# Full-array projections and small constant matmuls on TensorE in the first normalisation

## The chip, the cores and the metric

The kernel runs on one core of one Trainium2 chip. The metric is the device time of one execution in microseconds (us). The kernel before takes 1950.81 us in the median of three runs (1948.31 to 1952.43).

## What is computed

The input is x with shape (4, 64, 56, 56). Cut to what matters:

```python
x = x + conv(_gn(x))                    # a position-dependent 7x7 convolution
t = _to_tokens(x)                       # (4, 3136, 64)
t = t + attn(_ln_t(t))                  # this stage begins where the change is
t = t + experts(_ln_t(t))
x = _from_tokens(t, x)

def attn(x):                            # x: layer-normed tokens
    wa, wb, wc = att_w[:F], att_w[F:2*F], att_w[2*F:]
    scores = (x @ wa)[:, :, None] + (x @ wb)[:, None, :] + (x * wc) @ x^T
    attn = softmax(scores, axis=2) @ x
    ...                                 # three gates on x and attn
```

The attention's queries are therefore a projection of the normalised tokens: x times wc (and wa for the last row), plus a bias from wb.

## The kernel before

One core does three stages in turn: the convolution (to about 627 us of the span), the attention (to about 1409 us), and gates with experts. Each engine has its own program; they meet at semaphores. The change is in `attention`, whose text is printed below with the line numbers of the profile.

The four images lie in two pairs t (tile `xhat[:, t, :]` has image 2t on partitions 0 to 63 and image 2t+1 on 64 to 127). The 3136 tokens of an image are 7 blocks of 448 columns (`CH`), or 25 tiles of up to 128 tokens, in 7 groups (`NG`) of four tiles.

**First normalisation (pair 0).** TensorE runs `turn(0, g)` for g = 0 to 6 (four 128x128 float32 matmuls with `centre`, line 1033) and, two groups behind, `turn_back(0, g)` (four transposes, line 1046). Between them ScalarE copies and squares (`turn_out`, lines 1232 and 1236), VectorE takes the variance (1295, 1296), GpSimd the root (1002), VectorE scales (`normalize`, 1302), ScalarE copies the turned-back group out twice (`turn_back_out`, 1243 and 1245), and VectorE makes the low half (`lower`, 1309). Each engine's order is fixed by its loop. When the last `lower` is done, SyncE moves the key halves of images 0 and 1 into `front` (`stack(0)`, lines 942 to 947: six transfers an image).

**Projections.** `project(0, k, bank)` makes the queries of image 0 for the 7 blocks k. Each is two float32 matmuls with the same 64 rows of `xhat` and the same 64x64 `proj`, one into partitions 0 to 63 of the bank and one into 64 to 127 (line 1053). ScalarE writes `vh` (1188), VectorE the rest `vl` (1275). The attention's loop begins when all seven `vh` are there (`vh_done`) and the keys of image 0 have landed (`spread[0]`).

**The attention's loop.** It has steps i = 0 to 28, each of 13 slots s. In a step TensorE computes rough scores (line 1072, 64 rows, float16; 32 in step 0 and 28 in the others), whose row maxima VectorE takes (line 1362) out of a ring of three banks; the scores of the block before (1090), which ScalarE turns into exponentials (1215); and their sums (1111). Late in each step one transpose of the maxima (1172) sends a row by way of VectorE (`mrow`) and SyncE into `vl`, and the next image's block is projected (1053, up to image 3). Step 0 has no scores yet: its slots carry the second pair's `turn(1, s)` and `turn_back(1, s - 3)`. VectorE does `variance(1, g)` after every third maximum there. In step 1 VectorE does the low half of the second pair in one instruction (1315), and ScalarE its high half (1250).

Of the kernel before, what the change touches and what calls it, by code (L numbers as in the profile page):

```python
# [14 lines left out]
ALU = mybir.AluOpType  # L15
# [4 lines left out]
B, C, H, W = 4, 64, 56, 56  # L20
# [672 lines left out]
def columns_of(k):  # L693

    return slice(k * CH, (k + 1) * CH) if isinstance(k, int) else bass.ds(k * CH, CH)
# [10 lines left out]
def attention(nc, tok, tres, xa, xhat, xT, xs, vh, vl, wa, attn, early_added, last_in, t1_dram, in_t, rden_dram):  # L706
# [12 lines left out]
    with ExitStack() as ctx:  # L719
        def sb(name, shape, dt=F32):  # L720
            return ctx.enter_context(nc.sbuf_tensor(name, shape, dt))
# [23 lines left out]
        mpart = sb("at_mpart", [TT, NT, PARTS])  # L745
        mtop = sb("at_mtop", [TT, QT])
        mrow = sb("at_mrow", [QT, TT], F16)
        proj = sb("at_proj", [128, C])
        ones_row = sb("at_ones_row", [2, STRETCH], F16)
        vbias = sb("at_vbias", [128, 1])  # L750
        rden = sb("at_rden", [128, CH])
# [13 lines left out]
        ps_s = psum("at_ps_s", [128, 2, 2, BANK])  # L765
# [47 lines left out]
        def mat(name, i=0, n=128):  # L813
            a = TOK_COLS[name][0] + i * n
            return tok[:, a:a + n]

        def vec(name):
            a = TOK_COLS["tvec"][0] + TVEC[name]
            return tok[:, a:a + 1]
# [98 lines left out]
        with nc.Block() as block:  # L918
# [101 lines left out]

            @block.tensor
            def _(pe):
                def turn(t, g):

                    if g == 0:
                        pe.wait_ge(early_added, t + 1)
                    if g == (PIX - CH) // (GROUP * TT):
                        pe.wait_ge(added, t + 1)
                    if g >= 2:
                        pe.wait_ge(turned_out, t * NG + g - 1)  # L1030
                    for n in group_tiles(g):
                        w = tile_tokens(n)
                        ins = pe.matmul(turn_bank(t, g)[0:w, (n % GROUP) * 128:(n % GROUP) * 128 + 128],
                                        tres[:, t, n * TT:n * TT + w], mat("centre"), start=True, stop=True)
                    ins.then_inc(turned, 1)

                def turn_back(t, g):

                    pe.wait_ge(normed, t * NG + g + 1)
                    if g >= 2 and t == 0:  # L1040
                        pe.wait_ge(split, g - 1)
                    elif g >= 2:
                        pe.wait_ge(back_out, t * NG + g - 1)
                    for n in group_tiles(g):
                        w = tile_tokens(n)
                        ins = pe.transpose(back_bank(t, g)[:, (n % GROUP) * TT:(n % GROUP) * TT + w],
                                           xT[0:w, t, n, :], mat("ident")[0:w, 0:w])
                    ins.then_inc(back, 1)

                def project(b, k, bank):  # L1050
                    image = slice(64 * (b % 2), 64 * (b % 2) + 64)
                    for copy in range(2):
                        ins = pe.matmul(bank[64 * copy:64 * copy + 64, :], proj[image, :], xhat[image, b // 2, columns_of(k)],
                                        start=True, stop=True, tile_position=(64 * (b % 2), 64 * copy))
                    ins.then_inc(v_done, 1)

                def rough_scores(b, q, i, j):

# [59 lines left out]
                for g in range(NG + 2):  # L1118
                    if g < NG:
                        turn(0, g)  # L1120
                    if g >= 2:
                        turn_back(0, g - 2)
                pe.wait_ge(ready, 1)
                pe.wait_ge(proj_set, 1)
                pe.wait_ge(back_out, NG)
                for k in range(NCH):
                    if k >= 4:
# [4 lines left out]
                def body(b, q, i, par):  # L1132
                    m, k = before(b, q, 1)
                    late = before(b, q, 2)[0]
                    attend = i > 0
                    places = rough_places(b, q)

                    def rough(place):
                        for j in places.get(place, ()):
                            rough_scores(b, q, i, j)  # L1140

                    if i == 1:
                        pe.wait_ge(back_out, PAIRS * NG)
                    if b < B and q == 0:
                        pe.wait_ge(spread[b], SPREAD)
                    for s in range(SL):
                        if attend and s >= LAG + 1 and s % 2 == 1:
                            for back in range(s - LAG - 1, s - LAG + 1):
                                for a in range(2):
                                    sums(m, i - 1, back, a)  # L1150
                        elif attend and s == 1 and i > 1:
                            for back in range(SL - LAG - 1, SL):
                                for a in range(2):
                                    sums(late, i - 2, back, a)
                        rough((s, 0))
                        for part in range(2):
                            if attend:
                                if s == 0 and part == 0:
                                    pe.wait_ge(top_in, 32 * (i + b))
                                scores(m, k, i - 1, 1 - par, s, part)  # L1160
                            rough((s, part + 1))
                        if not attend:
                            if s == 0:
                                pe.wait_ge(vl_done, NCH)
                            if s < NG:
                                turn(1, s)
                            if 0 <= s - BACK_AFTER < NG:
                                turn_back(1, s - BACK_AFTER)
                        if b < B and s == turn_at(q):
                            count = len(top_tiles(q))  # L1170
                            pe.wait_ge(top_done, i + 1)
                            pe.transpose(ps_m[0:count, TURN_BANK, 0:TT], mtop[:, 0:count],
                                         mat("ident")).then_inc(top_turned, 1)
                        if s == turn_at(q) and b < B - 1:
                            pe.wait_ge(rough_max, b * MAXIMA + rough_range(b, q).stop)
                            project(b + 1, q, ps_m[:, PROJECT_BANK, 0:CH])
# [88 lines left out]
            def _(v):  # L1265
                n = [0]

                def link(ins):
                    n[0] += 1
                    ins.then_inc(chain, 1)  # L1270
                    v.wait_ge(chain, n[0])
# [55 lines left out]
                    link(v.memset(xT[LAST:128, t, NT - 1, :], 0.0))  # L1327
                v.memset(prob_last[:, :], 0.0).then_inc(prob_zero, 1)
                v.memset(mpart[64:128, NT - 1, :], 0.0)
                link(v.tensor_scalar(proj[:, :], mat("drop")[:, 0:C], vec("wc"), None, ALU.mult))  # L1330
                v.tensor_copy(proj[:, C - 1:C], vec("wa")).then_inc(proj_set, 1)
                v.wait_ge(folded, 1)
                v.tensor_copy(wa[:, :], ps_s[:, 0, 0, 0:3 * C])
                v.tensor_copy(vbias[:, :], ps_s[:, 0, 1, 0:1]).then_inc(ready, 1)
# [952 lines left out]
```

## Time and profile before

| what | us |
|---|---|
| median of 3 runs | 1950.81 |
| the profiled execution, its own time | 1950.62 |
| span of its instructions | 1948.7 |
| TensorE busy | 1691.5 |
| VectorE busy | 1200.2 |
| ScalarE busy | 1176.5 |
| GpSimd busy | 696.9 |

The profile's page gives busy time by engine, the span in 40 slices of 48.7 us with TensorE's granted clock in tenths, the waits and the costliest groups. The trace behind it gives single instructions. PE is TensorE's matmul, PEld its weight load, DVE is VectorE, ACT ScalarE, POOL GpSimd, SP SyncE. One float32 matmul of the program shows as two PE instructions of the trace (14 projections as 28); a transpose and a float16 matmul as one.

### The profile page before, as it was taken

The numbers are of one execution on the slowest core, as the hardware profiler recorded it, in microseconds if no ns is written. First come the engines' busy times: TensorE is split into PE (matmuls) and PEld (weight loads), VectorE is DVE, ScalarE is ACT, GpSimd is POOL, SyncE is SP. The second block draws the span as 40 slices with busy tenths as digits, with TensorE's granted clock in tenths as the row PEclk, the third lists the DMA queues.
The fourth block names the chain that finished last, engine by engine and source line by source line (L and its number), as shares of the span: only waits on it lengthen the run. The fifth ranks groups of instructions, "written<-read, shape, count | busy, mean of one in ns | idle before, by whom it ended". The sixth has DMA issues, their size and how long they took to land. (4 is left out here: it accounts for less than half of the span.)

```text
span 1948.7 us, 33831 instructions
## 1 busy us (share of the span) xinstructions
PE 1691.5 (87%) x13143; PEld 622.7 (32%) x13143; DVE 1200.2 (62%) x1798; ACT 1176.5 (60%) x1605; POOL 696.9 (36%) x401
## 2 busy tenths in 40 slices
PE   4468778778765789999999999999897999999998
PEld 1011111111112434443433443344353334433333
DVE  3139999999985666666666666566265435453333
ACT  2799989989942445444444454444464556565664
POOL 0798978978856310000000000000130214332222
PEclk9799999999987689999999999999987999999999
DMA  2121211211221210000000000100121000010000
GB/s 98 82 101 48 84 37 48 84 44 41 84 95 70 87 34 16 16 15 15 16 16 13 14 15 16 46 15 16 22 79 32 8 5 8 8 41 8 8 10 9
DMA packets 27712, 73.27 MB, mean 38 GB/s; under 512 B 6968, under 2 KB 16184, under 8 KB 26160
## 3 DMA queue, kind: packets, MB, share of 16 engines
q1 hardware_dynamic: 27424, 70.31, 11.3%
q8 instruction: 100, 1.64, 0.4%
q10 hardware_dynamic: 144, 0.96, 0.1%
q14 instruction: 44, 0.36, 0.1%
HBM read 47.84 MB, written 13.62 MB: 32 GB/s over the span
## 5 line engine op out<-in xcount | busy, mean ns | idle before, releaser
L1362 DVE TENSOR_REDUCE at_mpart<-at_ps_m 128x1 f32<-128x384 f32 (+3 forms) x800 | 396.1, 556 | 167.8 <-PE at_ps_m L1072 167.3
L1215 ACT ACTIVATE at_prob<-at_ps_s 128x896 f32<-128x896 f32 x336 | 305.0, 917 | 317.3 <-PE at_ps_s L1090 309.4
L411 POOL TENSOR_TENSOR cm_diff<-front 128x1792 f32<-128x1792 f32 x98 | 320.5, 3274 | 68.9 <-POOLq L113 38.8
L477 DVE TENSOR_TENSOR cm_prod<-cm_ps_ev,win 128x1792 f32<-128x1792 f32 x168 | 333.0, 2018 | 5.3 <-ACT cm_ps_ev L531 1.3
L1881 ACT ACTIVATE ge_hid<-ge_ps,ffn 128x448 f32<-128x448 f32 x448 | 249.7, 634 | 122.1 <-PE ge_ps L1748 122.1
L1111 PE MATMUL at_ps_a<-at_prob,win 128*64 128x448 f32 x1344 | 292.0, 555 | 0.0
L1090 PE MATMUL at_ps_s<-vh,front 64*128 64x448 f16 x1344 | 253.6, 353 | 13.8 <-ACT at_prob L1215 7.8
L1090 PE MATMUL at_ps_s<-vl,front 64*128 64x448 f16 x1344 | 253.1, 352 | 0.0
L642 PE MATMUL cm_ps_acc<-cm_prod,cst 128*32 128x504 f32 x1456 | 197.4, 616 | 60.2 <-DVE cm_prod L477 26.9
L1010 POOL TENSOR_TENSOR attn<-attn 64x448 f32<-64x448 f32 x28 | 31.6, 1127 | 502.1 <-DMA attn<-attn 502.1
L1725 PE MATMUL ge_ps<-ge_hid,ffn 128*64 128x448 f32 x896 | 194.1, 554 | 0.5 <-DVE ge_part L2059 0.4
L517 ACT ACTIVATE cm_hid<-cm_ps_hid,cst 128x1792 f32<-128x1792 f32 x98 | 171.0, 1744 | 0.0
L1072 PE MATMUL at_ps_m<-front,vh 64*128 64x384 f16 (+3 forms) x800 | 161.6, 341 | 10.5 <-DVE at_mpart L1362 9.2
L1748 PE MATMUL ge_ps<-attn,w1h 128*128 128x448 f16 (+1 forms) x448 | 160.5, 358 | 0.0
L1748 PE MATMUL ge_ps<-attn,w1l 128*128 128x448 f16 (+1 forms) x448 | 159.1, 355 | 0.0
L510 ACT ACTIVATE cm_diff<-cm_diff 128x1792 f32<-128x1792 f32 x98 | 147.8, 1508 | 13.7 <-POOL cm_diff L411 13.7
L2052 DVE COPY ge_wide<-ge_ps 128x448 f32<-128x448 f32 x112 | 69.9, 624 | 134.5 <-PE ge_ps L1738 134.1
L596 PE MATMUL cm_ps_hid<-cm_diff,cst 32*32 32x448 f32 x2744 | 102.5, 554 | 55.6 <-ACT cm_hid L517 37.8
L418 POOL TENSOR_TENSOR cm_lg<-cm_lg,cm_topb 128x448 f32<-128x448 f32 x98 | 112.2, 1151 | 48.0 <-DVE cm_topb L465 48.0
L2059 DVE SCALAR_TENSOR_TENSOR ge_part<-ge_ps,ffn,ge_wide 128x448 f32<-128x448 f32 x112 | 76.4, 682 | 77.2 <-PE ge_ps L1725 75.6
L1111 PEld LDWEIGHTS at_ps_a<-at_prob,win 128*64 128x64 f32 x1344 | 82.2, 137 | 124.9 <-issue 95.3
L2116 POOL TENSOR_TENSOR ge_total<-ge_part 128x448 f32<-128x448 f32 x28 | 32.0, 1144 | 245.7 <-DVE ge_part L2059 245.7
(228 smaller groups left out, 1964.2 us busy)
## 6 DMA issues: line engine op xcount, KB each, us to landing
win<-x_dram SPq DMA_DIRECT2D x28, 868.0 KB
at_rden<-rden_dram SPq DMA_DIRECT2D x28, 224.0 KB, 3.3
x_dram<-win SPq DMA_DIRECT2D x4, 962.0 KB
conv_out<-cm_cout SPq DMA_DIRECT2D x28, 112.0 KB, 3.9
win<-x SPq DMA_DIRECT2D x2, 1568.0 KB, 13.3
t_dram<-front SPq DMA_DIRECT2D x2, 1568.0 KB, 7.3
attn<-attn SPq DMA_DIRECT2D x28, 112.0 KB, 2.3
front<-t_dram SPq DMA_DIRECT2D x2, 1568.0 KB, 9.2
```

Source lines behind the costliest of these rows:

```text
L411: pool.tensor_tensor(diff[:, s % ND, 0:n, :].rearrange("p n (r c) -> p n r c", c=W), a.rearrange("p n (r c) -> p n r c", c=W), b, ALU.subt ...
L477: v.tensor_tensor(halves_of(s)[:, hs, :, 0:CH].rearrange("p s (r c) -> p s r c", c=W), ev.rearrange("p s (r c) -> p s r c", c=W), window_o ...
L517: act.activation(hid[0:n, s % 2, :, :], ps_hid[0:n, :, 0:CH], ACT.Relu, bias=vec("t2")[0:n]).then_inc(hrelu_done, 1)
L642: ins = pe.matmul(ps_acc[32 * r:32 * r + 32, hs, 0:CH + EXT], mat("tap_in", 32), halves_of(s)[:, hs, r, :], start=(k == 0), stop=(k == STE ...
L1072: pe.matmul(ps_m[0:w, j % RB, 0:n], queries, xs[rows, b, kb * KEYS:kb * KEYS + n], start=True, stop=True, tile_position=(64 * half, 0)).th ...
L1090: ins = pe.matmul(bank[:, a, :], xs[rows, m, at:at + TT], half[rows, m, columns_of(k)], start=(part + h == 0), stop=(part + h == 2), tile_ ...
L1111: ins = pe.matmul(ps_a[64 * a:64 * a + 64, at], xT[:, m // 2, key, 64 * i:64 * i + 64], moving, start=(s == 0), stop=(s == SL - 1), tile_p ...
L1215: act.activation(prob_of(s)[0:w, 0:a, :], ps_s[0:w, (s + 1 - par) % 2, 0:a, 0:CH], ACT.Exp).then_inc(exp_done, 1)
L1362: v.tensor_reduce(mpart[0:w, a, part:part + 1], ps_m[0:w, j % RB, 0:rough_columns(e)], AX.X, ALU.max).then_inc(rough_max, 1)
L1725: ins = pe.matmul(out_bank(b, k, ep)[64 * a:64 * a + 64, 0:CH], mat("w2", n, C), hid[:, j % NHB, :], start=(h == 0), stop=(h == 1), tile_p ...
L1748: ins = pe.matmul(hidden_bank(j)[:, 0:CH], w[:, n * 128:(n + 1) * 128], own16[b // 2][:, b % 2, columns_of(k)], start=(h == 0), stop=(h == 1))
L1881: act.activation(hid[:, j % NHB, :], hidden_bank(j)[:, 0:CH], ACT.Gelu, bias=mat("b1", n, 1)).then_inc(gelu_done, 1)
```

## The change

It does three things. The projections of image 0 become one matmul a block, of all 128 rows of `xhat` by a 128x128 `proj_first` whose lower 64 rows are zero. Those of images 1 to 3 become one matmul of 64 rows and 128 columns instead of two of 64 columns. And `keep_running` puts extra matmuls of `ident` by `ident` (128x128 float32, result unused) into TensorE's program: four before each `turn_back(0, g)`, four before the first projection, two at the start of each of the 13 slots of step 0, and eight at the start of step 1. VectorE makes the wider `proj` and `proj_first` at the start of the stage: three instructions more.

```diff
-        proj = sb("at_proj", [128, C])
+        proj = sb("at_proj", [128, 2 * C])
+        proj_first = sb("at_proj_first", [128, 2 * C])
...
+                def keep_running(bank, times):
+
+                    for _ in range(times):
+                        pe.matmul(bank[:, 0:128], mat("ident"), mat("ident"), start=True, stop=True)
...
                 def project(b, k, bank):
+                    if b == 0:
+                        pe.matmul(bank, proj_first[:, :], xhat[:, 0, columns_of(k)], start=True,
+                                  stop=True).then_inc(v_done, 1)
+                        return
                     image = slice(64 * (b % 2), 64 * (b % 2) + 64)
-                    for copy in range(2):
-                        ins = pe.matmul(bank[64 * copy:64 * copy + 64, :], proj[image, :], xhat[image, b // 2, columns_of(k)],
-                                        start=True, stop=True, tile_position=(64 * (b % 2), 64 * copy))
-                    ins.then_inc(v_done, 1)
+                    pe.matmul(bank, proj[image, :], xhat[image, b // 2, columns_of(k)], start=True, stop=True,
+                              tile_position=(64 * (b % 2), 0)).then_inc(v_done, 1)
...
                     if g >= 2:
+                        keep_running(ps_s[:, 1, 1, :], 4)
                         turn_back(0, g - 2)
                 pe.wait_ge(ready, 1)
                 pe.wait_ge(proj_set, 1)
+                keep_running(ps_s[:, 1, 1, :], 4)
                 pe.wait_ge(back_out, NG)
...
                     for s in range(SL):
+                        if not attend or i == 1 and s == 0:
+                            keep_running(ps_a, 2 if not attend else 8)
...
+                v.memset(proj_first[64:128, :], 0.0)
-                link(v.tensor_scalar(proj[:, :], mat("drop")[:, 0:C], vec("wc"), None, ALU.mult))
-                v.tensor_copy(proj[:, C - 1:C], vec("wa")).then_inc(proj_set, 1)
+                link(v.tensor_scalar(proj[:, :], mat("drop"), vec("wc"), None, ALU.mult))
+                v.tensor_copy(proj[:, C - 1:C], vec("wa"))
+                link(v.tensor_copy(proj[:, 2 * C - 1:2 * C], vec("wa")))
+                v.tensor_copy(proj_first[0:64, :], proj[0:64, :]).then_inc(proj_set, 1)
```

TensorE at the end of the first normalisation, before the change: the last groups' turns and transposes and the 14 projections (`win` is where `xhat` lies, `tok` holds the constants).

```order
L1033 MATMUL at_ps_m<-tok,front 64x128
L1046 MATMUL at_ps_m<-tok,win 128x128 x4
L1046 MATMUL at_ps_a<-tok,win 128x128 x4
L1046 MATMUL at_ps_m<-tok,win 128x64
L1053 MATMUL at_ps_s<-win,at_proj 64x448 x14
```

The same place in the changed kernel (line 1027 is the extra matmul, 1039 the turn, 1052 the transpose, 1058 the projection of image 0):

```order
L1039 MATMUL at_ps_m<-tok,front 64x128
L1027 MATMUL at_ps_s<-tok 128x128 x4
L1052 MATMUL at_ps_m<-tok,win 128x128 x4
L1027 MATMUL at_ps_s<-tok 128x128 x4
L1052 MATMUL at_ps_a<-tok,win 128x128 x4
L1027 MATMUL at_ps_s<-tok 128x128 x4
L1052 MATMUL at_ps_m<-tok,win 128x64
L1027 MATMUL at_ps_s<-tok 128x128 x4
L1058 MATMUL at_ps_s<-win,at_proj_first 128x448 x7
```

Nothing is reordered; four extra matmuls stand ahead of each group of transposes and of the seven projections, which were fourteen.

TensorE where step 0 ends and step 1 begins, before the change:

```order
L1072 MATMUL at_ps_m<-front,vh 128x448
L1072 MATMUL at_ps_m<-front,vh 128x384
L1172 MATMUL at_ps_m<-tok,at_mtop 4x128
L1053 MATMUL at_ps_m<-win,at_proj 64x448 x2
L1072 MATMUL at_ps_m<-front,vh 128x384 x2
L1090 MATMUL at_ps_s<-vh,front 128x448 x2
```

And in the changed kernel (1080 is the rough score, 1184 the transpose of the maxima, 1062 the projection, 1098 the score):

```order
L1080 MATMUL at_ps_m<-front,vh 128x448
L1080 MATMUL at_ps_m<-front,vh 128x384
L1027 MATMUL at_ps_a<-tok 128x128 x2
L1184 MATMUL at_ps_m<-tok,at_mtop 4x128
L1062 MATMUL at_ps_m<-win,at_proj 128x448
L1027 MATMUL at_ps_a<-tok 128x128 x10
L1080 MATMUL at_ps_m<-front,vh 128x384 x2
L1098 MATMUL at_ps_s<-vh,front 128x448 x2
```

Ten extra matmuls now stand between the projection and the first rough and true scores of step 1: two of the last slot of step 0 and the eight of step 1.

## Rows read from the trace of the kernel before

**Rows 1.** The page: TensorE's granted clock in 40 slices.

```profile
PEclk9799999999987689999999999999987999999999
```

**Rows 2.** Stretches with busy times, PEclk (share of full speed), DMA share, GB/s.

```profile
core 0: us, PE busy (x) PEld busy (x) DVE busy (x) ACT busy (x) POOL busy (x), PEclk, DMA share, GB/s
632.00:642.00 10.00, 5.37 (x43) 4.64 (x42) 6.61 (x14) 7.11 (x14) 6.71 (x4) 1.00 0.73 306
642.00:645.00 3.00, 3.00 (x15) 2.51 (x14) 1.51 (x4) 2.30 (x5) 2.38 (x2) 0.50 0.02 5
652.00:663.00 11.00, 10.72 (x28) 3.44 (x28) 4.88 (x8) 4.12 (x8) 0.00 (x0) 0.50 0.58 144
681.00:689.00 8.00, 4.99 (x32) 3.35 (x33) 6.29 (x15) 3.13 (x6) 4.63 (x3) 1.00 0.00 0
690.00:697.00 7.00, 5.86 (x19) 2.30 (x18) 6.29 (x15) 1.92 (x4) 1.15 (x3) 0.50 0.01 2
697.00:706.00 9.00, 7.62 (x34) 2.87 (x36) 4.94 (x16) 5.03 (x4) 0.00 (x0) 0.50 0.01 2
```

**Rows 3.** Timeline of the first normalisation, PE; columns start us, length us, engine, line.

```profile
636.20 0.66 PE L1046 MATMUL at_ps_m<-tok,win 128*128 128x128 f32 x4 [2.29 <-DVE win L1302]
636.70 1.06 PE L1033 MATMUL at_ps_m<-tok,front 128*128 128x128 f32 x8
...
641.96 1.88 PE L1033 MATMUL at_ps_m<-tok,front 128*128 128x128 f32 x8
...
649.50 1.09 PE L1046 MATMUL at_ps_a<-tok,win 128*128 128x128 f32 x4 [1.58 <-DVE attn L1309]
```

**Rows 4.** Timeline of the projections of image 0: PE, ACT and SP.

```profile
652.05 10.72 PE L1053 MATMUL at_ps_s<-win,at_proj 64*64 64x448 f32 x28 [1.16 <-ACT win L1243]
652.81 0.87 SPq L942 DMA_DIRECT2D front<-attn  x1
...
662.81 0.64 ACT L1188 ACTIVATE vh<-at_ps_s,at_vbias 128x448 f16<-128x448 f32 x1 [0.86 <-PE at_ps_s L1053]
663.50 0.82 PE L1072 MATMUL at_ps_m<-front,vh 64*128 64x384 f16 x3 [0.73 <-ACT vh L1188]
```

**Rows 5.** One stretch, columns as in rows 2, at the end of image 0's key transfers.

```profile
658.75:659.00 0.25, 0.25 (x4) 0.20 (x2) 0.01 (x1) 0.21 (x1) 0.00 (x0) 0.50 0.09 11
```

**Rows 6.** Timeline of step 0: a maximum, a turn, its copies, DVE's waits.

```profile
664.16 0.60 DVE L1362 TENSOR_REDUCE at_mpart<-at_ps_m 128x1 f32<-128x384 f32 x1
...
665.24 2.08 PE L1033 MATMUL at_ps_s<-tok,front 128*128 128x128 f32 x8
...
667.84 0.60 ACT L1236 ACTIVATE attn<-at_ps_s 128x512 f32<-128x512 f32 x1
668.47 0.69 DVE L1295 TENSOR_REDUCE at_var<-attn 128x8 f32<-128x512 f32 x1 [2.79 <-ACT attn L1236]
...
676.49 0.69 DVE L1295 TENSOR_REDUCE at_var<-attn 128x8 f32<-128x512 f32 x1 [2.79 <-ACT attn L1236]
...
683.86 0.69 DVE L1295 TENSOR_REDUCE at_var<-attn 128x8 f32<-128x512 f32 x1 [1.64 <-ACT attn L1236]
```

**Rows 7.** TensorE's waits from 626 to 725: total us, times, longest.

```profile
PE at_ps_m L1072 <- DVE at_mpart L1362: 9.2, 10, 2.1
```

**Rows 8.** Timeline of the end of step 0 and start of step 1, PE.

```profile
697.42 0.37 PE L1172 MATMUL at_ps_m<-tok,at_mtop 128*4 128x128 f32 x1 [1.19 <-DVE at_mtop L1379]
697.72 1.76 PE L1053 MATMUL at_ps_m<-win,at_proj 64*64 64x448 f32 x4
700.54 0.56 PE L1090 MATMUL at_ps_s<-vh,front 64*128 64x448 f16 x2 [0.62 <-DMA vl<-at_mrow]
```

**Rows 9.** Timeline of the end of step 2: the projection beside the exponentials.

```profile
748.76 1.73 ACT L1215 ACTIVATE at_prob<-at_ps_s 128x896 f32<-128x896 f32 x2 [1.78 <-PE at_ps_s L1090]
749.61 0.97 PE L1053 MATMUL at_ps_m<-win,at_proj 64*64 64x448 f32 x4
750.51 1.72 PE L1111 MATMUL at_ps_a<-at_prob,win 128*64 128x448 f32 x8
```

## Prediction

> **What bounds the kernel now.** I read the page's clock line first [rows 1]: TensorE runs at full clock nearly throughout, but slices 12 to 15 (536 to 731 us) show 0.8, 0.7, 0.6 and 0.8. The change touches the last two of them. Then the stretches [rows 2]: the granted clock of TensorE is 1.00 (2.4 GHz) from 632 to 642 us, 0.50 (1.2 GHz) from 642 to 645, 0.50 through the whole of 652 to 663, 1.00 from 681 to 689, and 0.50 again from 690 to 706. What did the engine do before? It was busy 5.37 of 10 us with full-array matmuls in the first stretch, and in the third 10.72 of 11 us, without a pause, in pairs of 64x64 tiles, and stayed at half clock. So a busy engine alone did not bring the clock up there; full-array work did in others.
>
> Then the timeline, for what ends each wait. In the first normalisation TensorE waits for VectorE ahead of four of the seven groups of transposes, 2.29 us the first time and 1.58 us the last [rows 3], so TensorE is not the bound, except that a turn at half clock takes 1.88 us where it takes 1.06 at full. The projections are different: TensorE is the only busy engine of the chain, ScalarE's 0.64 us hang behind each, and the first rough score waits for the last `vh` [rows 4]. In step 0 TensorE and VectorE exchange work: VectorE waits 2.79, 2.79 and 1.64 us for a turned group, the first two at half clock and the third at full [rows 6]. Step 1's scores wait for a transfer [rows 8] and then run at half clock until about 706 [rows 2]. From then on TensorE is busy nearly all the time, and all that comes earlier here should come earlier at the end.
>
> **The first normalisation.** 28 extra matmuls in seven groups of four, and four more behind them. Four full-array 128-column float32 matmuls take 1.06 us at full clock and 1.88 at half [rows 3]. Where the engine waited 2.29 to 1.58 us, 1.06 us costs nothing. Ahead of the second and fourth groups it did not wait, so these become up to 1.0 us later. Against that, if the clock stays full, the turn of 1.88 becomes 1.06 and the transposes of 1.09 become 0.66 [rows 3], 1.25 us together. I take it that this sum carries to the sixth group: its transposes begin 0.6 us earlier and end at 649.5 instead of 650.6. Four extra matmuls and the short seventh group take until 650.7, the last four until 651.8. Before, TensorE waited there 1.16 us for ScalarE [rows 4], so these four cover a wait. Net -0.2 us: the projections begin at 651.8 instead of 652.05. Bounds: -1.5 (nothing of the last four on the path) and +4 (0.55 us late in each of seven groups). VectorE's three new small instructions come before its first variance, while it waits for ScalarE anyway; I cost them at nothing, and at most the 0.4 us of one 448-column instruction if that cover were too short.
>
> **The projections of image 0.** Before: 14 matmuls in 10.72 us at half clock, 1.53 a block (the two tiles of a pair run beside each other, so halving their number saves nothing by itself). At full clock 0.77 a block, 5.4 in all: from 651.8 to 657.2. The last `vh` adds 0.64 us [rows 4]: 657.85. Two extra matmuls (0.53) stand before the first rough score, which begins at 658.4 instead of 663.50 [rows 4]: -5.1 us. **What is late next** is the key transfer of image 0. Its six transfers start at 652.81 [rows 4] and their traffic is over (a DMA share of 0.09) by 659.0 [rows 5], 6.2 us later. That was hidden behind 663.50 and is not now. Since the last group's transposes come about 1.1 us earlier, it would end at 657.9, level with 657.85. If it does not move, 1.1 us of the gain is lost; that goes into the range.
>
> **Step 0.** Before, 4.97 us passed from the first rough score (663.50) to the first variance (668.47). Now: the first score and its maximum 0.9 (a maximum takes 0.60 [rows 6], a score 0.3), the turn 1.06 instead of 2.08, ScalarE's two instructions 1.1, together 3.2: -1.8. The next wait, of 2.79, becomes the 1.64 of the third, which already stood at full clock [rows 6]: -1.15. Later waits stay. The 26 extra matmuls, 0.53 us a slot, fall where TensorE waits for a maximum (9.2 us in ten waits up to 725, of which 2.1 in step 1 [rows 7]). A last 0.05 from the transpose of the maxima. Sum -3.0; bounds -4 and +1 (half of the slots delayed by 0.3).
>
> **Start of step 1.** Behind the transpose of the maxima come 0.2 us to the projection, the projection 0.9, ten extra matmuls 2.65, two rough scores 0.35: 4.1 us to the first score. Before it was 3.12 (697.42 to 700.54), set by the transfer of the maxima [rows 8]. So +1.0. Then the scores run at full clock at once: about 5.6 us of work between 700.54 and 706.5 at half clock become 2.8: -2.8; bounds 0 and -3.3.
>
> **The other 21 projections** are one matmul instead of two. The pair takes 0.90 us of the queue (749.61 to 750.51), but the sums behind it wait for the exponential that ends at 750.49 [rows 9]. A faster projection meets that wait. Nothing; bounds -1 and +2 (0.1 us more each, if the wide weight load shows).
>
> **Sum**: -0.2 - 5.1 - 3.0 + 1.0 - 2.8 = -10.1 us. The profiled execution took 1950.62 us, the median of the runs is 1950.81, 0.2 apart. Predicted: 1940.5 us. A measurement of this kernel can tell about 0.2% (3.9 us) from no change, so "faster" means under 1946.9 and "slower" over 1954.7.
>
> **Rivals.** (1) *The clock falls late in step 0.* There the turns are over, and the rest is transposes, rough scores of 64 rows and the extra matmuls. Before, just this mix stood at 0.50 from 690 to 697, with TensorE busy 5.86 of 7 us, while 681 to 689, with turns, stood at 1.00 with 4.99 of 8 [rows 2]. If 0.53 us of full-array work a slot does not hold it, the way from the transpose of the maxima to the first score is 0.3 + 1.76 + 5 + 0.5 = 7.6 us instead of 3.1: +4.5 in place of +1.0. The eight extra matmuls then at least bring the clock up sooner, so some of the -2.8 stays. -0.2 - 5.1 - 2.9 + 4.5 - 1.4 = -5.1: 1945.5 us. By the Trainium skill, "TensorE: Matmul & The Clock Gate", Part 4, a transpose does not count as TensorE being busy for the clock; the rows of 690 to 697 agree with that but don't show it alone.
>
> (2) *The fill of the array is not what matters*, and the projections stay at half clock, 10.7 us. The extra matmuls then cost instead of paying. Place: step 0, where a slot's two take 1.0 us at half clock and 26 take 13 us, against 7 us of waits of TensorE there [rows 7]: up to +6, of which I keep 4 because the clock was not at half all the time. The four before the projections and the two before the first score add 1.5 at half clock, step 1 has +4.5 and -2.8 as a best case, of which I keep half. 1.5 + 4 + 4.5 - 1.4 = +8.6: 1959 us. It decides at one point: whether the clock is 0.50 or 1.00 in the projections. For it speaks the skill's same page, Part 1: there the clock follows how busy the engine has been, and nothing is said of how many rows and columns a matmul fills. By that rule the projections before, busy for 10.72 us, would have run at full clock, and a fuller array could add nothing. The trace differs, 0.50 throughout [rows 2, 4], and the measurement decides; so this rival gets little.
>
> (3) *The gain shrinks in the loop of the first normalisation*: the 1.06 us ahead of transposes that did not wait reaches the last group, and the key transfers do not move. +4 there and +1.1: -10.1 + 5.3 = -4.8, about 1945.8, and with any other miss it is no difference that can be told.
>
> **How the numbers follow.** The forecast 0.60, rival 1 0.17, rival 3 0.10, rival 2 0.08, and 0.05 for a larger gain. A shifted start can also make the clock fall and rise at other places later; I allow some 2 us either way for it. The forecast's own range is 1937 to 1944; rivals 1 and 3 lie inside 1949. Range 1936.5 to 1948.5, which leaves out rival 2 and the tails. Faster: 0.60 + 0.05 and most of rivals 1 and 3, 0.77. Same: 0.14. Slower: 0.09.
>
> **What would show it.** Right: clock 1.00 from 632 on without a gap, seven projections in about 5.4 us, the first rough score near 658.4, VectorE's first two waits in step 0 under 2 us, the first score of step 1 near 693, and 29 steps of unchanged length behind it. Wrong: projections of 1.5 us a block (rival 2); a clock of 0.50 in step 0's last slots and ten extra matmuls in 5 us (rival 1); projections that begin after 653 (rival 3); a first rough score that waits for a DMA.

## Result and profile after

The changed kernel takes 1946.53 us in the median of nine runs (1943.01 to 1948.76), the kernel before 1952.43 in the nine beside it. The recorded ratio is 0.9976, 95% interval 0.9967 to 0.9985: faster, but by 0.24% and not by the 0.52% forecast. (The two medians alone stand at 0.9970, a gain of 0.30%. The text goes by the ratio, which has an interval, and by the pieces of the profiles.) The profiled execution took 1945.97 us, 4.65 less than the one before.

The page's granted clock, to be read beside [rows 1]: slices 14 and 15 are 0.8 and 0.9 now, not 0.6 and 0.8.

```profile
PEclk9799999999987899999999999999987999999999
```

Stretches of the changed kernel, columns as in [rows 2]:

```profile
636.00:659.00 23.00, 18.57 (x121) 14.61 (x121) 16.90 (x35) 15.13 (x29) 9.92 (x6) 1.00 0.35 118
660.00:666.00 6.00, 5.67 (x24) 3.87 (x24) 2.15 (x4) 1.08 (x2) 0.00 (x0) 0.50 0.40 89
670.00:676.00 6.00, 5.78 (x24) 4.90 (x25) 3.18 (x8) 1.08 (x2) 2.27 (x2) 0.50 0.00 0
680.00:683.00 3.00, 3.00 (x16) 2.56 (x14) 0.88 (x3) 1.56 (x3) 0.15 (x1) 0.50 0.00 0
686.00:700.00 14.00, 11.21 (x75) 7.72 (x77) 10.23 (x29) 5.11 (x8) 3.16 (x4) 1.00 0.01 2
```

The clock is 1.00 through the whole first normalisation and the projections, as forecast. Then it is at 0.50 three times in step 0, which was not, and 1.00 from 686 on, where [rows 2] had 0.50 from 690 to 706.

The timeline of TensorE and SyncE from the normalisation to step 0 (start us, length us, engine, line; 1039 turn, 1052 transposes, 1027 extra matmul, 1058 projection, 943 the first key transfer, 1080 rough score):

```profile
642.42 1.06 PE L1039 MATMUL at_ps_m<-tok,front 128*128 128x128 f32 x8
...
649.32 0.63 PE L1052 MATMUL at_ps_a<-tok,win 128*128 128x128 f32 x4 [0.70 <-DVE attn L1321]
...
651.97 5.43 PE L1058 MATMUL at_ps_s<-win,at_proj_first 128*128 128x448 f32 x14
652.17 0.87 SPq L943 DMA_DIRECT2D front<-attn  x1
...
659.45 1.15 PE L1027 MATMUL at_ps_a<-tok 128*128 128x128 f32 x4 [2.05 <-DMA front<-attn]
660.52 0.82 PE L1080 MATMUL at_ps_m<-front,vh 64*128 64x384 f16 x3
```

The turn that took 1.88 us in [rows 3] takes 1.06, the transposes 0.63 instead of 1.09, and the projections 5.43 us instead of 10.72 [rows 4]. But the first extra matmul of step 0 waits 2.05 us for a DMA, image 0's keys. They are released 7.28 us after SyncE's first issue (652.17 to 659.45). Behind that wait the clock falls. The lull in the traffic that [rows 5] shows 6.2 us after the first issue is here too, at the same distance, and the release comes about 1 us behind it:

```profile
658.25:658.50 0.25, 0.00 (x0) 0.00 (x0) 0.25 (x1) 0.00 (x0) 0.00 (x0) 1.00 0.06 6
```

Step 0 and the start of step 1, TensorE and VectorE (1307 variance, 1184 transpose of the maxima, 1062 projection of image 1, 1098 score):

```profile
662.10 2.08 PE L1039 MATMUL at_ps_s<-tok,front 128*128 128x128 f32 x8
663.97 1.06 PE L1027 MATMUL at_ps_a<-tok 128*128 128x128 f32 x4
...
665.33 0.69 DVE L1307 TENSOR_REDUCE at_var<-attn 128x8 f32<-128x512 f32 x1 [2.79 <-ACT attn L1248]
...
673.87 0.69 DVE L1307 TENSOR_REDUCE at_var<-attn 128x8 f32<-128x512 f32 x1 [2.79 <-ACT attn L1248]
...
682.20 0.69 DVE L1307 TENSOR_REDUCE at_var<-attn 128x8 f32<-128x512 f32 x1 [2.08 <-ACT attn L1248]
...
696.04 0.27 PE L1184 MATMUL at_ps_m<-tok,at_mtop 128*4 128x128 f32 x1 [0.77 <-DVE at_mtop L1394]
696.24 1.02 PE L1062 MATMUL at_ps_m<-win,at_proj 64*128 64x448 f32 x2
697.18 2.50 PE L1027 MATMUL at_ps_a<-tok 128*128 128x128 f32 x20
...
699.79 0.35 PE L1098 MATMUL at_ps_s<-vh,front 64*128 64x448 f16 x2
```

VectorE's waits for turned groups are 2.79, 2.79 and 2.08 us, against 2.79, 2.79 and 1.64 in [rows 6]: nothing gained. Two extra matmuls take 1.06 us of a slot at half clock. Ten take 2.50 us before step 1's first score, which comes 3.75 us behind the transpose of the maxima, 3.12 in [rows 8]. TensorE's waits for maxima, 9.2 us in ten waits in [rows 7]:

```profile
PE at_ps_m L1080 <- DVE at_mpart L1377: 8.4, 6, 2.2
```

The end of step 1, the same place in its step as [rows 9] in step 2: the wide projection takes 0.95 us of the queue where the pair took 0.90, and the exponential ended at 722.08, 0.07 before the sums begin. The wait that hid a faster projection does not hide a slower one.

```profile
720.35 1.73 ACT L1227 ACTIVATE at_prob<-at_ps_s 128x896 f32<-128x896 f32 x2 [1.78 <-PE at_ps_s L1098]
721.20 1.02 PE L1062 MATMUL at_ps_m<-win,at_proj 64*128 64x448 f32 x2
722.15 1.72 PE L1119 MATMUL at_ps_a<-at_prob,win 128*64 128x448 f32 x8
```

### The profile page after: what moved, and what is told of

The parts are those of the page before. It is cut to its first block and busy times, and to the rows that moved or that the text cites. A ratio compares the mean times of both kernels' runs of the same rounds, so it can differ in the third digit from the quotient of the medians.

```text
span 1944.2 us, 33986 instructions
## 1 busy us (share of the span) xinstructions
PE 1694.6 (87%) x13219; PEld 636.8 (33%) x13219; DVE 1200.1 (62%) x1801; ACT 1177.0 (61%) x1605; POOL 697.2 (36%) x401
## 5 line engine op out<-in xcount | busy, mean ns | idle before, releaser
L1080 PE MATMUL at_ps_m<-front,vh 64*128 64x384 f16 (+3 forms) x800 | 157.1, 336 | 8.8 <-DVE at_mpart L1377 8.4
```

What stands on the lines that cost most here:

```text
L1080: pe.matmul(ps_m[0:w, j % RB, 0:n], queries, xs[rows, b, kb * KEYS:kb * KEYS + n], start=True, stop=True, tile_position=(64 * half, 0)).th ...
```

## Where the time went

The stage does not begin at the same time in every profile: its first matmul starts at 628.47 us before and 628.92 after, and between 625.6 and 630.9 in all profiles here, since the convolution ahead of it, which no edit touches, varies. So pieces are measured from that start. "First rough" runs from the stage's first matmul to the first rough score, "step 0" to the transpose of the maxima, "score" from there to the first true score, "step 1" to the next such transpose.

| kernel | first rough | step 0 | score | step 1 | sum |
|---|---|---|---|---|---|
| before | 35.03 | 33.92 | 3.12 | 23.82 | 95.89 |
| changed | 31.60 | 35.52 | 3.75 | 21.21 | 92.08 |
| forecast | 29.93 | 30.9 | 4.1 | 21.0 | 85.9 |

The stage's head gains 3.8 us where 10.1 were forecast. What follows it gains 1.2 more: the loop from step 1's transpose to step 27's is 2.47 us shorter (653.99 to 651.52, table under "The projections"), all behind it 1.28 longer. The stage starts 0.45 late. Sum: -3.81 - 2.47 + 1.28 + 0.45 = -4.55, which is the difference of the spans (1948.7 and 1944.2). No edit touches what lies behind the loop, and it takes between 569.9 and 571.7 us in all profiles here.

## The experiments

Extra matmuls that have no use are in most of these kernels; no_fillers and turns_only have none. All compute the whole result. The edits refer to the changed kernel unless they say otherwise.

**The wait for the keys.** fill8 puts work into it:

```diff
                     project(0, k, first_bank(k))
+                keep_running(ps_a, 8)
                 pe.wait_ge(vh_done, NCH)
```

> Edit: eight more extra matmuls right behind the seven projections, where the changed kernel's TensorE waited 2.05 us for image 0's keys. Theory A (that wait let the clock fall to 0.50, and step 0's extra matmuls then ran at half clock and cost time): the clock stays 1.00 from 632 us on, step 0 (first rough score to the transpose of the maxima, 35.5 us in the changed kernel and 33.9 before) takes 31 to 32.5 us, and the whole gains 3 to 4 us on the changed kernel, about 0.9960 of before. Theory B (the 26 extra matmuls of step 0 delay VectorE's maxima at any clock): the clock stays up but step 0 stays at 34.5 us or more, and the time is the changed kernel's within 1 us.

early_keys takes it away by sending the first half of image 0's keys, whose three groups are ready earlier:

```diff
...                                    # keys_of(i, half): the two transfers of one key half
+                    if t == 0:
+                        sp.wait_ge(split, 3)
+                        keys_of(0, 0)
                     sp.wait_ge(split, NG + t)
...
-                        for half in range(2):
+                        for half in range(1 if (t, i) == (0, 0) else 0, 2):
```

> Edit: SyncE issues the two transfers of image 0's first key half after the third group's low half, not after the seventh. Theory A: the first extra matmul of step 0 no longer waits 2.05 us for a DMA but 0 to 0.8 us, the clock stays 1.00 or nearly so, the first rough score comes at 658.5 to 659 us, step 0 takes 31 to 32.5 us, and the whole gains 4 to 5.5 us on the changed kernel, about 0.9950 of before. Theory B: only the wait goes (1.5 to 2 us), step 0 stays at 34.5 us or more, about 0.9967.

early_fill has both edits.

> Edit: both of the earlier edits, eight extra matmuls behind the projections and image 0's first key half sent early. If the key transfer is what fill8 still waits for (its first rough score came 31.1 us behind the stage's start, 0.24 us of it an open wait): first rough score at 30.3 us behind the stage's start, step 0 at 32 us, 1 us faster than fill8: 0.9955 of before. If the eight extra matmuls themselves are now the bound: same as fill8 within 0.3 us.

after_again is the changed kernel unedited.

> The changed kernel once more, unedited. If the falls of the clock in step 0 follow from the 2.05 us wait alone, they stand at the same places again (a fall behind the wait, then two more) and step 0 takes 35.5 us within 0.1. If they depend on when the stage happens to begin, their number or place differs and step 0 differs by 1 us or more.

| kernel | ratio (95%) | first rough | step 0 | score | step 1 | sum |
|---|---|---|---|---|---|---|
| changed | 0.9976 (0.9967 to 0.9985) | 31.60 | 35.52 | 3.75 | 21.21 | 92.08 |
| after_again | one run | 31.54 | 35.56 | 3.75 | 21.20 | 92.05 |
| fill8 | 0.9962 (0.9950 to 0.9974) | 31.12 | 32.07 | 3.75 | 21.22 | 88.16 |
| early_keys | 0.9966 (0.9953 to 0.9979) | 29.84 | 34.15 | 3.75 | 21.22 | 88.96 |
| early_fill | 0.9964 (0.9951 to 0.9977) | 30.63 | 31.61 | 3.75 | 21.21 | 87.20 |

fill8, TensorE's timeline around the wait for the keys and at a later wait for a maximum, and its stretches:

```profile
660.85 0.68 PE L1027 MATMUL at_ps_a<-tok 128*128 128x128 f32 x4 [0.24 <-DMA front<-attn]
661.46 0.49 PE L1080 MATMUL at_ps_m<-front,vh 64*128 64x384 f16 x3
...
676.67 0.33 PE L1080 MATMUL at_ps_m<-front,vh 64*128 64x384 f16 x1 [1.50 <-DVE at_mpart L1378]
```

```profile
659.00:677.00 18.00, 12.88 (x88) 9.23 (x86) 12.89 (x32) 5.31 (x10) 7.02 (x4) 1.00 0.20 48
678.00:681.00 3.00, 3.00 (x15) 2.45 (x14) 1.72 (x4) 1.56 (x3) 0.79 (x1) 0.50 0.00 0
```

Theory A holds in fill8: eight more useless matmuls, and step 0 is 3.45 us shorter, because the wait is 0.24 us instead of 2.05 and the clock stays at 1.00 through it. (A had no later fall; there is one, at 678.) Against theory B (the 26 extra matmuls of step 0 cost at any clock) stand the same 26 in both. In early_keys the wait for the keys is gone (0.72 us for the last `vh` instead) and the clock did not fall there, but it fell three times later in step 0, and only 1.4 us of step 0 came back; A's number for it (31 to 32.5) missed. early_fill's head is 0.96 us shorter than fill8's, as expected; its ratio does not show it. The whole-kernel intervals of these three overlap; the pieces tell them apart, not the ratios.

after_again shows the changed kernel's falls at the same places; every profile of it, and of the three kernels that share its wait, of 1.82 to 2.06 us (no_step1, old_projections and half_rows, below), has step 0 at 35.52 to 35.57. But all these profiles also have the same clock ahead of the stage: it goes to 0.50 some 10.4 us before its first matmul and back to 1.00 some 3.3 us behind it. So their agreement does not test whether the places depend on that. fill8 and early_keys have the same clock ahead of the stage as well, and no fall where the changed kernel has its first. So the 2.05 us wait is the cause of the first fall.

The later falls are another matter. Even with the keys' wait filled, fill8 has three long waits for maxima in step 0, of 1.59, 1.50 and 1.86 us, and the clock falls 1.3 us behind the end of the second. The other kernels with two extra matmuls a slot have much the same waits, and one to three falls, each in such a wait or at most 1.5 us behind it. What decides behind which wait the clock falls is not shown. What step 0 takes goes with how long it ran at 0.50 (from the profile's clock records):

| kernel | extra matmuls in a slot | step 0 | of it at 0.50 |
|---|---|---|---|
| changed | 2 | 35.52 | 16.0 |
| early_keys | 2 | 34.15 | 10.2 |
| pairs_later (below) | 2 | 33.06 | 6.8 |
| fill8 | 2 | 32.07 | 3.4 |
| early_fill | 2 | 31.61 | 3.4 |
| before | 0 | 33.92 | 20.3 |
| no_fillers (below) | 0 | 33.74 | 19.8 |
| quiet_step0 (below) | 0 | 33.38 | 19.3 |
| no_step0 (below) | 0 | 33.98 | 18.4 |

An estimate from changed, fill8 and early_fill: each us at half clock makes a step 0 with two a slot 0.29 us longer, and without any it would take 30.9; early_keys and pairs_later lie within 0.35 us of it. The four kernels without extra matmuls in step 0 lie 2.2 to 3.1 us under what it gives for their time at half clock: there the 26 are not free.

**The fillers one by one.** no_step0 leaves out the 26 of step 0, no_step1 the 8 of step 1, no_fillers all; quiet_step0 is early_fill without the 26, three_a_slot is early_keys with three a slot.

```diff
                         if not attend or i == 1 and s == 0:        # the changed kernel's two lines
                             keep_running(ps_a, 2 if not attend else 8)
...
+                        if i == 1 and s == 0:                      # in their place: no_step0, quiet_step0
+                            keep_running(ps_a, 8)
...
+                        if not attend:                             # in their place: no_step1
+                            keep_running(ps_a, 2)
...
+                            keep_running(ps_a, 3 if not attend else 8)   # second line: three_a_slot
```

> Edit: the changed kernel without the 26 extra matmuls of step 0; the others stay. Theory A: step 0 runs as before, mostly at half clock, 33 to 34 us; step 1's eight extra matmuls begin at half clock (about 4 us), its first score comes 6 to 7.5 us behind the transpose of the maxima instead of 3.75. The sum is the changed kernel's time plus 0 to 2 us. Theory B: step 0 falls to 32 us or less, since what delayed it is gone.

> Edit: the changed kernel without the eight extra matmuls at the start of step 1. The first score comes 3.1 us behind the transpose of the maxima instead of 3.75 us. If the eight are what holds the clock there, it falls behind that transpose and step 1 (first score to next transpose) takes 23 us or more instead of 21.2; if the scores alone hold it, 21.2 us, and the eight cost 0.6 us for nothing.

> Edit: the changed projections without any extra matmul. If filling the array raises the clock by itself (theory A's base): the seven projections begin at 0.50 and end at 1.00, about 7.5 to 8.5 us instead of 10.7; the gain on before is at most 2.5 us, 0.9985 to 1.0000. If fill does not matter: 10.7 us and 1.0000.

> Edit: early_fill without the 26 extra matmuls of step 0. Theory A (they hold the clock once it is up): the clock falls within step 0, which takes 33 to 34 us as before, and the first score comes 5 to 7 us behind the transpose of the maxima. If the projections and the eight behind them were enough: step 0 at 31 us or less.

> Edit: early_keys with three extra matmuls a slot of step 0 instead of two. There the clock fell three times in step 0 although no wait of 2 us stood ahead of it, and step 0 took 34.15 us. If two a slot are just too few to hold the clock: no fall, step 0 at 32 to 33 us. If the falls come from elsewhere and the extra work only costs: 34.5 us or more.

| kernel | ratio (95%) | first rough | step 0 | score | step 1 | sum |
|---|---|---|---|---|---|---|
| no_step0 | 0.9980 (0.9971 to 0.9989) | 30.52 | 33.98 | 5.84 | 21.21 | 91.55 |
| no_step1 | one run | 31.56 | 35.57 | 3.02 | 22.76 | 92.91 |
| no_fillers | 0.9985 (0.9976 to 0.9994) | 32.19 | 33.74 | 3.12 | 24.50 | 93.55 |
| quiet_step0 | one run | 30.19 | 33.38 | 5.41 | 22.83 | 91.81 |
| three_a_slot | one run | 30.07 | 32.30 | 3.97 | 21.22 | 87.56 |

no_step0 is the plainest verdict on the change: without the 26, step 0 is 1.5 us shorter, the head as a whole 0.5 us shorter, and the ratio the same. In the changed kernel they gained nothing. In early_fill they do: quiet_step0, without them, has step 0 1.8 us longer and the first score 1.7 us later (what stands behind the transpose begins at half clock). The eight of step 1 cost 0.7 us (3.75 against 3.02); step 1 is 1.55 us shorter with them (21.21 against 22.76). That they save it is not shown: in no_step1 the clock falls only at 710.3 us, 12 us into step 1 and beside a wait of 2.14 us for a maximum which the changed kernel has too, and quiet_step0, which has the eight, falls at the same place and takes 22.83. three_a_slot has one fall where early_keys had three, but early_fill and pairs_later, with the same instructions in step 0, differ by one fall as well, so one profile does not show the third matmul to be the reason. no_step1, quiet_step0 and three_a_slot are one run each.

The numbers forecast for these runs were mostly met; short of them fell no_step0's first score (5.84, forecast 6 to 7.5) and no_step1's step 1 (22.76, forecast 23 or more), and three_a_slot had one fall where its forecast had none. No kernel leaves out only the 32 extra matmuls ahead of the projections; that these hold the clock is read from no_fillers, where it is 0.50 from 646.2 to 656.4.

**The projections.** old_projections keeps every extra matmul and has the pairs of 64x64 tiles back; half_rows projects image 0 with 64 rows and 128 columns.

```diff
-                    if b == 0:
-                        pe.matmul(bank, proj_first[:, :], xhat[:, 0, columns_of(k)], start=True,
...
+                    for copy in range(2):                          # old_projections
+                        ins = pe.matmul(bank[64 * copy:64 * copy + 64, :], proj[image, 0:C], ...
```

> Edit: all extra matmuls stay, all projections are pairs of 64x64 tiles again (28 PE instructions for image 0). The clock is 1.00 as they begin. Theory F (the share of the array that a matmul fills matters for the clock): it falls to 0.50 within the projections and they take 8 to 9.5 us, then step 0 starts late and at half clock: the time is that of before within 2 us. Theory R (the skill's rule: a busy TensorE keeps its clock): it stays 1.00, the projections take 5.4 us, and the time equals the changed kernel's within 1 us.

> Edit: image 0's projections take 64 rows by 128 columns like those of the later images, without the zero-padded 128x128 weights. The array is half filled, all columns used. Theory F: the clock falls to 0.50 within the projections, 8 to 9.5 us. If only the columns count, it stays 1.00 and they take 5.4 us.

The projections in old_projections and in no_fillers (the first fence and the second), and two stretches of each:

```profile
653.34 5.48 PE L1059 MATMUL at_ps_s<-win,at_proj 64*64 64x448 f32 x28
634.00:660.00 26.00, 21.14 (x155) 16.02 (x153) 18.34 (x35) 17.69 (x34) 11.67 (x7) 1.00 0.43 156
661.00:666.00 5.00, 4.67 (x20) 3.42 (x19) 1.49 (x3) 0.53 (x2) 0.00 (x0) 0.50 0.54 130
```

```profile
650.33 8.52 PE L1058 MATMUL at_ps_s<-win,at_proj_first 128*128 128x448 f32 x14 [1.16 <-ACT win L1251]
650.30:655.30 5.00, 4.97 (x7) 2.50 (x8) 2.13 (x4) 1.48 (x4) 0.00 (x0) 0.50 0.44 112
657.00:659.00 2.00, 1.85 (x5) 0.57 (x3) 1.57 (x3) 1.65 (x4) 0.00 (x0) 1.00 0.68 188
```

Theory F is wrong, theory R right, for a clock that is up: the pairs take 5.48 us at 1.00, half_rows 5.53, the whole array 5.43. All three have the same head (92.03, 92.03, 92.08 us), and old_projections the ratio 0.9980 (0.9965 to 0.9994). So the one matmul a block, the change's first half, is worth nothing beside the extra matmuls. Alone it is worth something: in no_fillers the projections begin at 0.50 and the clock comes up within them, 8.52 us instead of 10.72, where the pairs before never brought it up (nor in turns_only, below, which has them too: 10.72 us at 0.50). Whether 64 rows and 128 columns would bring it up was not run.

pairs_later is early_fill with only the later images' projections as pairs.

> Edit: early_fill with the projections of images 1 to 3 as pairs of 64x64 tiles again. The steps of the loop were each 0.05 us longer in the changed kernel. If that is the wide projection: from the second to the last transpose of the maxima 0.9 to 1.0 us less (650.6 us where the clock does not fall in it, 1.65 more for each fall), and step 0 unchanged at 31.6 us. If it is something else: no difference in the steps.

| from the transpose of step 1 to that of step 27, no fall of the clock | us |
|---|---|
| wide projections (changed, fill8, no_fillers, quiet_step0, half_rows) | 651.15 to 651.52 |
| pairs (old_projections, pairs_later, turns_ahead, turns_only) | 650.37 to 650.90 |
| before: pairs, clock at 0.50 twice (881 to 884, 1236 to 1239) | 653.99 |

The wide projection costs 0.75 us over the loop, in the means of these rows (651.32 and 650.57). The 2.47 us by which the changed kernel's profile is shorter there are the two falls in the profile of before, 1.7 us each, less 0.95 for the wide projection in that profile. The falls are no effect of the change: after_again, the changed kernel once more, has one and takes 653.40; no_step0 and early_keys, with the same loop, had one, early_fill two, old_projections none. That the changed kernel's profile has none is luck. What the change itself is worth is then some 3.1 us (an estimate: 3.81 in the head less 0.75), 0.16%, which is inside the measured interval. In pairs_later step 0 was 33.06 us, not 31.61, with two falls: the same instructions up to there as early_fill. The two differ in the clock ahead of the stage, which went to 0.50 10.6 us before its start in the one and 11.9 in the other; that this is the reason is not shown.

**The order in step 0.** VectorE's waits for turned groups were 1.64 us even at full clock. turns_only is the kernel before with the turn ahead of the slot's second two rough scores, turns_ahead has the same on top of early_fill, with pairs for the later images.

```diff
                         rough((s, 0))
+                        if not attend:
+                            if s == 0:
+                                pe.wait_ge(vl_done, NCH)
+                            if s < NG:
+                                turn(1, s)
                         for part in range(2):
...                                    # and taken out of their old place, behind the second two
```

> Edit: the kernel before, with nothing but the turns of step 0 ahead of the slot's second two rough scores. If the waits for turned groups are a matter of order (2.79, 2.79 and 1.64 us before): step 0 takes 28 to 30.5 us at a mostly halved clock instead of 33.9, and the whole gains 3.5 to 6 us, 0.9970 to 0.9982 of before. If the order helps only with the clock at full: step 0 at 33 us or more and no difference.

> Edit: early_fill, with the later images' projections as pairs again, and in step 0 each turn of the second pair ahead of the slot's second two rough scores, so that VectorE finds the turned group ready. In fill8 VectorE waited 1.70, 1.70, 1.64 and 0.91 us for turned groups. If those waits are what is left to gain in step 0: it takes 27 to 29 us instead of 31.6, and with 0.9 us less in the loop (0.05 us a projection) the whole is 4 to 5 us faster than early_fill, about 0.9940 of before. If VectorE only waits elsewhere (for the rough scores that now stand behind the turns): 31 us and 0.9960.

| kernel | ratio (95%) | first rough | step 0 | score | step 1 | sum |
|---|---|---|---|---|---|---|
| turns_only | 0.9968 (0.9956 to 0.9980) | 35.00 | 29.16 | 3.13 | 24.45 | 91.74 |
| pairs_later | 0.9940 (0.9917 to 0.9962) | 30.65 | 33.06 | 3.70 | 21.22 | 88.63 |
| turns_ahead | 0.9918 (0.9899 to 0.9936) | 30.65 | 26.52 | 3.70 | 21.22 | 82.09 |

turns_ahead, VectorE's only wait for a turned group and the whole stretch of TensorE's clock:

```profile
664.16 0.69 DVE L1320 TENSOR_REDUCE at_var<-attn 128x8 f32<-128x512 f32 x1 [0.29 <-ACT attn L1261]
638.00:700.00 62.00, 55.09 (x387) 39.72 (x387) 49.62 (x110) 33.66 (x59) 22.77 (x15) 1.00 0.18 56
```

Moving five lines in the kernel before makes step 0 4.8 us shorter. Its head gains 4.15 us, a little more than the 3.81 of the whole change; the intervals of the two ratios overlap. Not all of the 4.8 us need be the order, since its step 0 ran at 0.50 for 15.5 us and not 20.3. VectorE's waits for turned groups went from 2.79, 2.79 and 1.64 us to one of 1.31. With the extra matmuls beside it the clock never falls between 638 and 700 us, and TensorE's waits for maxima in step 0 are down to 0.86, 0.61 and 1.39 us. The kernel takes 1934.74 us (1931.67 to 1939.22), 0.82% less than before and beyond the interval of the changed kernel. It is the best of those tried by its median and its head; its interval overlaps that of pairs_later. Both kernels gained a little more than was expected of them: turns_ahead 26.52 us in step 0 and 0.9918, where 27 to 29 and about 0.9940 stood, turns_only 0.9968 against 0.9970 to 0.9982.

## Why the prediction was wrong

- **The first normalisation** was right: projections 23.05 us behind the stage's start instead of 23.58, -0.5 where -0.2 was forecast. The waits absorbed the extra matmuls.
- **The projections** took 5.43 us (forecast 5.4). But the first rough score came 1.67 us late against the forecast. The step that failed: "their traffic is over (a DMA share of 0.09) by 659.0, 6.2 us later", taken as the time when the keys are there. The first issue did come 1.1 us earlier in the stage, as forecast, and the traffic's lull again 6.2 us behind it, but the release of TensorE came at 7.28. That is 1.1 us of the 1.67; the two extra matmuls behind it, at half clock, took 1.07 us and not 0.53, which is the rest. The prediction named this transfer as what is late next and took it for a loss of at most 1.1 us.
- **Step 0** is the main miss: +1.6 instead of -3.0. The failed step is that the clock would still be full there. The wait of 2.05 us that came from the first miss let it fall, and it was at 0.50 for 16.0 of the 35.5 us. VectorE's first two waits for a turned group stayed at 2.79 us; in fill8, at full clock, they are 1.70 (forecast 1.64 for the second). With it failed a term put at nothing: that the 26 extra matmuls fall into TensorE's waits. At half clock a slot's two take 1.06 us, not 0.53, and without them (no_step0) step 0 is 1.5 us shorter. Of the 4.6 us between forecast and measurement, filling the wait gave 3.45 back (fill8) and taking it away 1.4 (early_keys, where the clock fell later). The size of the step at a full clock was right, as far as the estimate above goes: 30.9 in both. (The terms 0.9, 1.06 and 1.1 of the prediction make 3.06 and not the 3.2 it gives, 0.14 us that change nothing.)
- **Start of step 1**: +0.6 (forecast +1.0) and -2.6 (forecast -2.8), right.
- **The later projections** were costed at nothing with +2 as the bound; they cost 0.75 us.
- **Behind the head** the profile gained 2.47 us in the loop by the clock's falls, which is luck and is in the measured difference.
- **The rivals**: rival 1 had the right mechanism in the wrong place: the clock fell early in step 0, behind the key transfer, and was up at its end. Rival 2 had the projections at half clock whatever they fill. That fill does not matter is what old_projections shows for a clock that is up, and the clock was up as they began; for one that is down, no_fillers against before shows the opposite. The measured 1946.53 is within the range given, but by the ratio the gain is less than half of the one forecast.

By the Trainium skill, "TensorE: Matmul & The Clock Gate", Part 1, the clock follows how busy the engine has been. old_projections agrees with it: pairs of 64x64 tiles, back to back, stayed at 1.00 for 5.48 us. The kernel before does not: the same pairs, back to back for 10.72 us, stayed at 0.50 [rows 4].

## What to carry to other kernels

Useless matmuls that were to hold TensorE's clock through step 0 gained nothing here as long as one wait of 2.05 us ahead of them stood open: cost the longest wait that will be uncovered by the gain itself, here a key transfer, and put the filler there first. Read the arrival of a transfer from the wait that it releases, and where none is in the trace, add to the end of its traffic. Before paying for a faster clock, look whether the wait it shortens is a matter of order: one block moved within a slot gained as much in the head here as the whole change did.

## What was not expected

Half-array work did not bring the clock up in 10.72 us and did not let it fall in 5.48 us. Full-array work brought it up within 8.52 us.

The clock also falls deep in the loop, where TensorE is busy nearly all the time. In all profiles each fall from step 2 to the loop's end stands at the end of a wait of 1.1 to 2.0 us or at most 1.5 us behind it. Before its fall at 880.9 us the kernel before waits 1.12 us for the transfer of the maxima; the changed kernel waits 1.07 at the same point of its loop and does not fall. The first line is of before, the second of the changed kernel:

```profile
880.73 0.40 PE L1090 MATMUL at_ps_s<-vh,front 64*128 64x448 f16 x2 [1.12 <-DMA vl<-at_mrow]
877.59 0.36 PE L1098 MATMUL at_ps_s<-vh,front 64*128 64x448 f16 x2 [1.07 <-DMA vl<-at_mrow]
```

The fall at 1235.9 stands 0.4 us behind the end of such a wait of 2.02 us, which the changed kernel has too, again without a fall. A fall in the loop costs 1.6 to 2.1 us. What decides behind which of these waits the clock falls, and the number of falls in step 0 once the keys' wait is gone, stays open.
